# A megakernel of four gated attention and four gated feed-forward layers: decay table in one product per bank, and ScalarE's order in the gated experts' tiles

## Chip, cores and metric
One core of one Trainium2 chip runs the whole program in one launch. The metric is device time in microseconds (us) per execution; the figure of a kernel is the median of its timed runs. One further execution was taken by the hardware profiler; all rows come from that one.

## The reference, cut to what matters
The input x is 64 sequences of 64 tokens of 128 features (4096 tokens). Eight parts follow each other, every one of them x = x + tanh(gate) * part(layernorm(x)): four cross attentions ("x0" to "x3") on a context of the same size, and between them four feed-forward parts ("f0" to "f3"). Two of them matter here.

```python
# x0: 16 heads of 8 features; q from layernorm(x), k and v from the context
dist = abs(arange(S)[:, None] - arange(S)[None, :])        # S = 64
scores = einsum('bhqd,bhkd->bhqk', q, k) / sqrt(8) - time_decay * dist
out = einsum('bhqk,bhkd->bqhd', softmax(scores), v) @ wo + bo
# f0: a causal attention with rotary positions, then 8 experts, the best 2 of each token
g = silu(h @ w1[e].T) * (h @ w3[e].T)                      # 128 -> 256
out += (g @ w2[e].T) * weight[token, e]                    # 256 -> 128
```

## The kernel before, in words
The program has nine parts in a fixed order, and every engine (TensorE is PE, VectorE is DVE, ScalarE is ACT, GpSimd is POOL, SyncE is SP) has its own instruction stream, written out by hand with semaphores. After each part all engines meet at one semaphore (L2424, L2432, L2440, L2448), so a part starts when the last engine has ended the one before. Ahead of the first part each engine prepares constants; DVE's share is `prepare_vector` (L2790 ff), and the first part waits for it.

**Attention** (class Attention, used for x0, f0, x1 and x3). The 4096 tokens are 32 tiles of 128 rows (two sequences), four tiles to a group, eight groups. Scores of a tile are a matrix of 128 x 1024 (16 heads of 64 keys) over two PSUM banks; two such pairs of banks alternate. Tensor work of tile t, column c of group g, in order (`body`): `scores` of tile t+2, `turn` of tile t (eight transposes of the probabilities, L210), `values` of tile t-1 (32 small products, L222), and between them one projection of the next group or the output of the group before (L239 to L282). `scores` first waits for the keys of its group (`kblk`) and for the exponentials of tile t-2's scores, which frees the banks. In x0 it then puts the decay table into both banks: per bank two products of 128x128 identity by a 128x64 table, broadcast over eight heads to 512 columns, one for the table's high bits and one for its low bits (L192). These operands are of type fp32r, which keeps fewer bits of each number; the table is -|q-k| times the decay rate, in two parts so that none of its bits are lost. f0 puts its causal table the same way, one product per bank; x1 and x3 put none. Then come eight products of 64x64 by 512 columns, float32, that add the scores proper (L198).

DVE takes the row maxima (L434) and subtracts them (L436), ACT takes the exponential (L365) and copies the transposed probabilities out of PSUM (L358), DVE divides (L446, L448). Every group, ACT writes the keys of the next group (L343) and POOL spreads them over eight head blocks (L555, L558 eight times), which `scores` of the next group waits for.

**The gated experts' tiles** (class Gated). After routing, token rows lie in DRAM sorted by expert, in 71 tiles of 128 rows. Four engines run over them in step. PE in step j: `turn(j)` transposes the token rows (L946), `up(j-1)` multiplies by w1 and w3 (128 x 512, float32, L951), `turn_inner(j-2)` transposes the hidden rows in two halves (L958), `down(j-3)` multiplies by w2 (L966). Before `turn`, PE reads the tile's expert number from memory into a register. ACT in step j: `turned(j)` copies the transposed tokens (L1024), `turned_inner(j-2)` copies the transposed hidden rows (L1043), `silu(j-1)` takes the silu of one half of `up(j-1)` (L1030). DVE in step j: `hidden(j-1)` multiplies silu and the other half (L1186), `result(j-3)` weighs the result and forms the row numbers (L1195, L1198). POOL scatters the results to DRAM (L1258), SP fetches the sorted rows (L1276). All buffers between these steps are double, so a step waits for the one two tiles earlier.

ACT's order before, which the change touches (L1045 ff):

```python
for j in range(PAIR_TILES + 2):
    if j < PAIR_TILES:
        turned(j)
    if j >= 2:
        turned_inner(j - 2)
    if 1 <= j <= PAIR_TILES:
        silu(j - 1)
```

Of the kernel before, what the change touches and what calls it, by code (L numbers as in the profile page):

```python
# [18 lines left out]
I32 = mybir.dt.int32  # L19
ALU = mybir.AluOpType  # L20
# [3 lines left out]
P = 128  # L24
D = 128
B, S = 64, 64
# [7 lines left out]
HB = H // 2  # L34
# [13 lines left out]
HIGH = -4096  # L48
# [93 lines left out]
class Attention:  # L142
# [10 lines left out]
    def __init__(self, k, kind):  # L153
        self.k, self.kind = k, kind
        self.rope = kind == "f0"
        self.biases = {"x0": k.decay_parts, "f0": (k.causal,)}.get(kind, ())

        self.nq = nq = 2 if self.rope else 1
        self.s, self.past = k.signals(
            {n: GROUPS + 1 for n in ("stats", "rstd", "xn")}  # L160
            | {n: GROUPS for n in ("lnT", "hT", "aTp", "aT", "wo", "X")}
            | {n: nq * GROUPS for n in ("q", "QT", "k", "KT")} | {n: GROUPS for n in ("v", "V")}
            | {"kblk": 2 * GROUPS}
            | {n: TILES for n in ("scores", "shifted", "exp", "pv", "attn")} | {n: 2 * TILES for n in ("pT", "PT")}
            | {n: 0 if self.rope else 8 * GROUPS for n in ("ctx0", "ctx1")}
            | {f"{n}{g}": 16 * (kind == "x1") for n in ("half", "both") for g in range(GROUPS)})

        if self.rope:
            self.misc = {(0, "A"): "lnT", (0, "B"): "k", (0, "C"): "ks", (1, "A"): "q", (1, "B"): "qs",
                         (2, "A"): "v", (2, "B"): "aT", (3, "A"): "wo"}  # L170
        else:
            self.misc = {(0, "B"): "k", (0, "C"): "lnT", (1, "A"): "q", (1, "B"): "v", (2, "B"): "aT",
                         (3, "A"): "wo"}
# [5 lines left out]
    def tensor(self, pe):  # L179
# [4 lines left out]
        def scores(t, c, gp, g):  # L184

            pe.wait_ge(s["QT"], past["QT"] + (g + 1) * self.nq)
            pe.wait_ge(s["kblk"], past["kblk"] + 2 * g + 2)
            if not (isinstance(t, int) and t < 2):
                pe.wait_ge(s["exp"], past["exp"] + t - 1)
            for n in range(2):  # L190
                for i, table in enumerate(self.biases):
                    pe.matmul(k.bank[2 * (c % 2) + n], k.ident_r, table.unsqueeze(1).broadcast_to([P, HB, S]),  # L192
                              start=(i == 0), stop=False)
            for n in range(2):
                rows = slice(n * S, (n + 1) * S)
                for b in range(2):
                    at = c * P + b * S
                    last = pe.matmul(k.bank[2 * (c % 2) + n][b * S:(b + 1) * S, :],  # L198
                                     k.QT[gp][rows, at:at + S], k.Kblk[gp][rows, 2 * c + b, :, :],
                                     start=not self.biases, stop=True)  # L200
            last.then_inc(s["scores"], 1)

        def turn(t, c):
# [639 lines left out]
class Gated:  # L843
# [152 lines left out]
    def scalar(self, act):  # L996
        k, s, past = self.k, self.s, self.past

        def normalise(b):
            act.wait_ge(s["rstd"], past["rstd"] + b + 1)  # L1000
            if b >= self.RING:
                i = b % self.RING
                act.wait_ge(s[f"g_sent{i}"], past[f"g_sent{i}"] + 16 * 2 * self.BATCH * (b // self.RING))
            for c in range(self.BATCH):
                last = act.activation(self.rows(b)[:, c, 0:D], k.XH[:, b * self.BATCH + c, :], ACT.Copy,
                                      scale=self.batch("rstd", b)[:, c:c + 1])
            last.then_inc(s["g_rows"], 1)

        def turned_tokens(b):
            act.wait_ge(s["lnT"], past["lnT"] + b + 1)  # L1010
            at_least(act, s["logits"], b, past["logits"])
            for half in range(2):
                last = act.activation(self.at("hT")[:, half * GT:(half + 1) * GT], k.bank[half], ACT.Identity,
                                      scale=ATT_W(k.att_w, "ln2"))
            last.then_inc(s["hT"], 1)

        def exps(b):
            act.wait_ge(s["g_e"], past["g_e"] + b + 1)
            act.activation(self.batch("ex", b), self.batch("ex", b), ACT.Exp).then_inc(s["exp"], 1)

        def turned(j):
            act.wait_ge(s["xTp"], past["xTp"] + j + 1)
            at_least(act, s["up"], j - 1, past["up"])
            act.activation(self.at(f"xT{j % 2}"), k.bank[j % 2][:, 0:P], ACT.Identity, scale=ATT_W(k.att_w, "ln2"))\  # L1024
                .then_inc(s["xT"], 1)

        def silu(j):
            act.wait_ge(s["up"], past["up"] + j + 1)
            at_least(act, s["hid"], j - 1, past["hid"])
            act.activation(self.at(f"silu{j % 2}"), k.bank[2 + j % 2][:, 0:F0], ACT.Silu).then_inc(s["silu"], 1)  # L1030

        normalise(0)
        turned_tokens(0)
        for b in range(self.nb):
            if b + 1 < self.nb:
                normalise(b + 1)
            exps(b)
            if b + 1 < self.nb:
                turned_tokens(b + 1)
        def turned_inner(j):  # L1040
            act.wait_ge(s["pT"], past["pT"] + j + 1)
            at_least(act, s["y"], j - 1, past["y"])
            act.activation(self.at(f"hidT{j % 2}"), k.bank[4 + j % 2][:, 0:F0], ACT.Copy).then_inc(s["hidT"], 1)  # L1043

        for j in range(PAIR_TILES + 2):  # L1045
            if j < PAIR_TILES:
                turned(j)
            if j >= 2:
                turned_inner(j - 2)
            if 1 <= j <= PAIR_TILES:  # L1050
                silu(j - 1)


    def vector(self, dve):
# [1528 lines left out]
class Kernel:  # L2583


    def __init__(self, nc, ins, out, ctx):
# [5 lines left out]
        def sb(name, shape):  # L2592
            return ctx.enter_context(nc.sbuf_tensor(name, shape, F32))
# [31 lines left out]
        def ffn(name):  # L2625
# [21 lines left out]
        self.zero, self.gate, self.alpha = sb("zero", [P, 1]), sb("gate", [P, 4]), sb("alpha", [P, 1])  # L2647
        self.onesrow = sb("onesrow", [P, GT])
        self.top, self.rsum = sb("top", [P, 2 * H]), sb("rsum", [P, H])
        self.gates, self.decay, self.b2c = sb("gates", [P, 8]), sb("decay", [P, S]), sb("b2c", [P, D])[:, :]  # L2650
        self.bqs = {n: sb(f"bqs_{n}", [P, 1])[:, :] for n in ("x0", "x1", "x3")}
        self.wo = {n: sb(f"wo_{n}s", [P, D])[:, :] for n in ("x0", "x1", "x3")}
        self.bo = {n: sb(f"bo_{n}s", [P, D])[:, :] for n in ("x0", "x1", "x3")}
        self.wo["f0"] = ATT_W(self.att_w, "wo_f0")
        self.decay = self.decay[:, :]
        self.ident_r, self.causal, *self.decay_parts = (
            ctx.enter_context(nc.sbuf_tensor(n, [P, w], F32R))[:, :]
            for n, w in (("ident_r", P), ("causal_r", S), ("decay_high", S), ("decay_low", S)))
        self.wc, self.bc = sb("wc", [P, D])[:, :], sb("bc", [P, 2])
        self.blank = sb("blank", [P, MIX_ROW])[:, :]  # L2660

# [128 lines left out]
    def prepare_vector(self, dve):  # L2790

        for _ in range(2):
            dve.drain().then_inc(self.named["X"], 1)
        dve.wait_ge(self.s_gates, 1)
        dve.wait_ge(self.s_fold, 1)
        dve.memset(self.alpha[:, :], 0.1)
        dve.tensor_scalar(self.decay, CONST(self.const, "dist"), ROWS(self.rows, "decay"), None, ALU.mult)
        dve.tensor_copy(self.ident_r, CONST(self.const, "ident"))
        dve.tensor_copy(self.causal, CONST(self.const, "causal"))
        dve.drain()  # L2800
        split(dve, self.decay, self.tmp[:, 0:S], *self.decay_parts)
        dve.tensor_scalar(self.b2c, ROWS(self.rows, "b2_f2"), self.gates[:, 6:7], None, ALU.mult)
        dve.tensor_copy(self.wc, self.bank[3][:, 0:D])
        dve.tensor_tensor(self.bc[:, 0:1], self.bank[4][:, 0:1], ATT_W(self.att_w, "b2_x2"), ALU.add)
        for i, (n, g) in enumerate((("x0", 0), ("x1", 1), ("x3", 3))):
            dve.tensor_scalar(self.bqs[n], ATT_W(self.att_w, f"bq_{n}"), DK ** -0.5, None, ALU.mult)
            dve.tensor_scalar(self.wo[n], ATT_W(self.att_w, f"wo_{n}"), self.gates[:, g:g + 1], None, ALU.mult)
            dve.tensor_tensor(self.bo[n], self.bank[i][:, 0:D], ROWS(self.rows, f"bo_{n}"), ALU.add)
        dve.drain()
        for n, g in (("x0", 0), ("x1", 1), ("x3", 3)):  # L2810
            dve.tensor_scalar(self.bo[n], self.bo[n], self.gates[:, g:g + 1], None, ALU.mult)
        dve.tensor_scalar(self.bc[:, 1:2], self.bc[:, 0:1], D ** -0.5, None, ALU.mult)
        dve.tensor_scalar(self.alpha[:, :], self.alpha[:, :], self.gates[:, 7:8], None, ALU.mult)
        dve.drain().then_inc(self.s_prepared, 1)
# [14 lines left out]
```

## Time and profile before

| what | value |
|---|---|
| median of 3 runs | 1907.97 us |
| lowest, highest run | 1906.78, 1909.60 us |
| profiled execution, its own time | 1908.8 us |
| its span (first to last instruction) | 1906.5 us |
| busy share PE, DVE, ACT, POOL | 76%, 61%, 39%, 34% |
| mean granted TensorE clock | 0.863 of full |

The page lists times from the first instruction of the span. "PEld" is TensorE's weight load, which runs beside the products. The chain that ended last is followed back from the last instruction; it names for each moment the work that everything later hung on.

### The profile page before, as it was taken

How to read it: one execution, taken by the hardware profiler on the slowest of the kernel's cores; microseconds unless marked ns; L12 is line 12 of the kernel's file. 1: busy time of each engine (PE TensorE's matmuls, PEld its weight loads, DVE VectorE, ACT ScalarE, POOL GpSimd, SP SyncE). 2: the span in 40 equal slices, each digit the busy share in tenths (PEclk: the TensorE clock that was granted, in tenths of full speed). 3: DMA queues.
4: the chain of work that ended last, by engine and by line, in shares of the span. 5: the costliest groups of instructions: out<-in, count | busy, mean ns of one | idle time of the engine just before them, and what ended most of it. 6: DMA issues, size and time to landing. Idle time of an engine off the chain costs nothing.

```text
span 1906.5 us, 38460 instructions
## 1 busy us (share of the span) xinstructions
PE 1455.8 (76%) x12713; PEld 1045.2 (55%) x12713; DVE 1153.6 (61%) x3085; ACT 736.3 (39%) x1494; POOL 654.4 (34%) x771
## 2 busy tenths in 40 slices
PE   5999579886329983998529677997996404999997
PEld 3666345555315651666519543663664404888886
DVE  4777467775334443777506476885886882656664
ACT  2555134433105542665117442333664102444443
POOL 3333132330764453441454313663432142111111
PEclk9999789997559995999559896997999556999999
DMA  3029800000112213250031230000000013000000
GB/s 106 15 71 305 247 1 2 2 2 6 53 57 68 71 55 56 51 177 29 30 92 32 64 84 1 1 1 23 13 13 11 1 35 101 8 7 10 10 9 8
DMA packets 83613, 91.73 MB, mean 48 GB/s; under 512 B 7730, under 2 KB 69819, under 8 KB 82400
## 3 DMA queue, kind: packets, MB, share of 16 engines
q1 hardware_dynamic: 71808, 66.83, 12.0%
q0 software_dynamic: 11616, 22.44, 4.4%
q8 instruction: 111, 1.82, 0.4%
q14 instruction: 78, 0.64, 0.1%
HBM read 46.02 MB, written 44.46 MB: 47 GB/s over the span
## 4 chain that ended last, share of the span: by engine, by line
PE 52%; DVE 17%; POOL 9%; issue 8%; DVEq 6%; ACT 3%; DMA 3%; POOLq 1%; SPq 0%; ACTq 0%
PE psum L951 4%; PE psum L222 4%; PE psum L210 3%; PE psum L2028 3%; PE psum L198 3%; PE psum L1985 3%; PE psum L192 3%; PE psum L1986 3%; PE psum L1984 3%; PE psum L249 2%; POOL region_dram L1245 2%; DVE psum L436 2%; DVEq L435 2%; PE psum L1394 2%; PE psum L267 2%
## 5 line engine op out<-in xcount | busy, mean ns | idle before, releaser
L365 ACT ACTIVATE work<-psum 128x1024 f32<-128x1024 f32 x128 | 131.3, 1026 | 151.4 <-DVE psum L436 150.7
L434 DVE TENSOR_REDUCE top<-psum 128x16 f32<-128x1024 f32 x128 | 156.1, 1220 | 53.8 <-PE psum L198 53.4
L558 POOL TENSOR_SCALAR work<-work,const,zero 128x512 f32<-128x512 f32 x240 | 186.7, 812 | 0.0
L358 ACT ACTIVATE work<-psum 128x512 f32<-128x512 f32 x256 | 138.9, 595 | 115.2 <-PE psum L210 114.9
L436 DVE TENSOR_TENSOR psum<-psum,top 128x1024 f32<-128x1024 f32 x128 | 157.8, 1233 | 9.5
L198 PE MATMUL psum<-work 64*64 64x512 f32 x1024 | 149.7, 658 | 5.7 <-issue 3.2
L222 PEld LDWEIGHTS psum<-Vblk,work 128*64 128x64 f32 x4096 | 130.2, 138 | 41.4 <-issue 22.2
L222 PE MATMUL psum<-Vblk,work 128*64 128x64 f32 x4096 | 146.4, 224 | 5.1 <-DVE work L448 4.9
L210 PEld LDWEIGHTS psum<-const,work 128*128 128x128 f32 x1024 | 116.6, 143 | 60.8 <-issue 49.3
L619 POOL TENSOR_TENSOR rstd<-veps,minus_half 128x4 f32<-128x4 f32 x54 | 54.7, 1012 | 251.8 <-DVE veps L612 235.7
L210 PE MATMUL psum<-const,work 128*128 128x128 f32 x1024 | 139.4, 280 | 0.0
L2386 POOL DMA_INDIRECT out_dram<-work,arena_b x37 | 36.4, 983 | 274.1 <-DVE work L2338 272.3
L555 POOL TENSOR_TENSOR gate<-gate 128x1 f32<-128x1 f32 x32 | 6.9, 216 | 278.7 <-ACT work L343 172.1
L1984 PE MATMUL psum<-f_high,hx_high 128*128 (+1 forms) x259 | 99.3, 384 | 1.1 <-DVEq L112 1.1
L1258 POOL DMA_INDIRECT parts_dram<-work x71 | 69.4, 978 | 82.9 <-DVEq L1200 77.2
L1985 PE MATMUL psum<-f_low,hx_high 128*128 (+1 forms) x259 | 90.7, 350 | 0.0
L1986 PE MATMUL psum<-f_high,hx_low 128*128 (+1 forms) x259 | 90.6, 350 | 0.0
L2087 ACT ACTIVATE work<-psum 128x512 f32<-128x512 f32 x74 | 44.2, 598 | 112.0 <-PE psum L1986 112.0
L446 DVE RECIPROCAL rsum<-psum 128x16 f32<-128x16 f32 x128 | 32.3, 253 | 80.6 <-PE psum L222 80.6
L951 PE MATMUL psum<-arena_a,work 128*128 x142 | 80.8, 652 | 0.1
L2330 DVE TENSOR_TENSOR work<-work 128x512 f32<-128x512 f32 (+1 forms) x111 | 69.5, 626 | 16.4 <-issue 1.0
L2325 DVE TENSOR_TENSOR work<-psum,arena_b 128x512 f32<-128x512 f32 x74 | 51.2, 692 | 46.5 <-PE psum L1986 46.1
(416 smaller groups left out, 3393.7 us busy)
## 6 DMA issues: line engine op xcount, KB each, us to landing
region_dram<-X SPq DMA_DIRECT2D x16, 1152.0 KB, 12.2
work<-ctx_t_dram SPq DMA_DIRECT2D x32, 256.0 KB, 3.2
work<-region_dram SPq DMA_DIRECT2D x71, 72.0 KB, 1.9
X<-parts_dram POOLq DMA_DIRECT2D x16, 256.0 KB, 5.1
arena_b<-f_w_dram SPq DMA_DIRECT2D x2, 2048.0 KB, 12.9
arena_a<-f_w_dram SPq DMA_DIRECT2D x2, 1984.0 KB, 22.0
arena_a<-f_w_dram SPq DMA_DIRECT2D x2, 1536.0 KB, 13.3
mixed_dram<-blank SPq DMA_DIRECT2D x3, 900.0 KB, 11.0
```

The lines of the kernel that those rows point to most:

```text
L198: last = pe.matmul(k.bank[2 * (c % 2) + n][b * S:(b + 1) * S, :], k.QT[gp][rows, at:at + S], k.Kblk[gp][rows, 2 * c + b, :, :], start=not ...
L210: last = pe.transpose(k.bank[4 + half][:, p * P:(p + 1) * P], k.probs[c % 2][:, at:at + P], ident)
L222: last = pe.matmul(k.bank[6][b * S:(b + 1) * S, p * S:(p + 1) * S], k.PT[c % 2][:, p * P + b * S:p * P + (b + 1) * S], k.Vblk[gp][:, at:at ...
L358: act.activation(k.PT[c % 2][:, half * GT:(half + 1) * GT], k.bank[4 + half][:, :], ACT.Copy).then_inc(s["PT"], 1)
L365: act.activation(k.probs[c % 2][:, :].rearrange("p (h n) -> p h n", h=H), k.scores[c % 2], ACT.Exp).then_inc(s["exp"], 1)
L434: dve.tensor_reduce(top, sc, AX_X, ALU.max)
L436: dve.tensor_tensor(sc, sc, top.unsqueeze(2).broadcast_to([P, H, S]), ALU.subtract).then_inc(s["shifted"], 1)
L558: last = pool.tensor_scalar(k.Kblk[gp][:, :, h, :], src, CONST(k.const, "head")[:, h:h + 1], k.zero[:, 0:1], ALU.mult, ALU.add)
L951: pe.matmul(k.bank[2 + j % 2], self.at(f"xT{j % 2}"), k.arena_a[:, bass.ds(e * 2 * F0, 2 * F0)], start=True, stop=True).then_inc(s["up"], 1)
L1984: pe.matmul(out, x[0], k.w3_parts[0][:, bass.ds(at, cols)], start=True, stop=False)
L1985: pe.matmul(out, x[0], k.w3_parts[1][:, bass.ds(at, cols)], start=False, stop=False)
L1986: return pe.matmul(out, x[1], k.w3_parts[0][:, bass.ds(at, cols)], start=False, stop=True)
```

## The change
Two edits. In x0, the decay table of a bank is put by one product where there were two. Its stationary operand is a new matrix `rates` of 128 x 128 (rows 0 to 63 hold the high bits of the rate, rows 64 to 127 the low bits, each at the two columns that stand for the row's position), its moving operand `dist` is the table of distances, which has the same 64 rows twice. The two tables of the decay go, and DVE's preparation computes the rate's two parts, the matrix and the distances in their place. f0 keeps its causal table, x1 and x3 have none as before. In the gated experts' tiles, ACT's order in a step becomes turned(j), silu(j-1), turned_inner(j-2).

```diff
@@ Attention.__init__
-        self.biases = {"x0": k.decay_parts, "f0": (k.causal,)}.get(kind, ())
+        self.table = kind in ("x0", "f0")
@@ Attention.tensor, scores
             for n in range(2):
-                for i, table in enumerate(self.biases):
-                    pe.matmul(k.bank[2 * (c % 2) + n], k.ident_r, table.unsqueeze(1).broadcast_to([P, HB, S]),
-                              start=(i == 0), stop=False)
+                if self.kind == "x0":
+                    pe.matmul(k.bank[2 * (c % 2) + n], k.rates, k.dist.unsqueeze(1).broadcast_to([P, HB, S]),
+                              start=True, stop=False)
+                elif self.kind == "f0":
+                    pe.matmul(k.bank[2 * (c % 2) + n], k.ident_r, k.causal.unsqueeze(1).broadcast_to([P, HB, S]),
+                              start=True, stop=False)
@@ Gated.scalar
             if j < PAIR_TILES:
                 turned(j)
+            if 1 <= j <= PAIR_TILES:
+                silu(j - 1)
             if j >= 2:
                 turned_inner(j - 2)
-            if 1 <= j <= PAIR_TILES:
-                silu(j - 1)
@@ prepare_vector
-        dve.tensor_scalar(self.decay, CONST(self.const, "dist"), ROWS(self.rows, "decay"), None, ALU.mult)
+        high, both = self.rate[:, 0:1], self.rate[:, 1:2]
+        dve.tensor_scalar(high.bitcast(I32), ROWS(self.rows, "decay").bitcast(I32), HIGH, None, ALU.bitwise_and)
+        dve.tensor_copy(self.dist, CONST(self.const, "dist"))
         dve.tensor_copy(self.ident_r, CONST(self.const, "ident"))
         dve.tensor_copy(self.causal, CONST(self.const, "causal"))
         dve.drain()
-        split(dve, self.decay, self.tmp[:, 0:S], *self.decay_parts)
+        dve.tensor_copy(both[0:S], high[0:S])
+        dve.tensor_tensor(both[S:P], ROWS(self.rows, "decay")[S:P], high[S:P], ALU.subtract)
+        dve.drain()
+        ident = CONST(self.const, "ident")
+        dve.tensor_tensor(self.tmp[:, 0:S], ident[:, 0:S], ident[:, S:P], ALU.add)
+        dve.drain()
+        for half in range(2):
+            dve.tensor_scalar(self.rates[:, half * S:(half + 1) * S], self.tmp[:, 0:S], both, None, ALU.mult)
```

## Rows read from the trace of the kernel before

**Rows 1.** Windows: one group of x0, one of x3 (columns: see prediction).
```profile
162.70:184.20 21.50, 21.50 (x263) 14.37 (x261) 15.66 (x31) 12.01 (x19) 7.19 (x10) 1.00 1.11 299
1376.10:1394.60 18.50, 17.53 (x246) 11.73 (x248) 15.07 (x32) 11.91 (x18) 7.20 (x10) 1.00 0.05 15
```
**Rows 2.** Chain in order of time, one group of x0: start, us, what.
```profile
76.77 1.14 PE psum L192 x4
...
82.48 0.93 PE psum L192 x4
```
**Rows 3.** Timeline of x0: start, us, engine, line, operation, count, idle before.
```profile
77.28 0.40 PE L192 MATMUL psum<-decay_high,ident_r 128*128 128x512 f32 x1
...
77.51 0.40 PE L192 MATMUL psum<-decay_low,ident_r 128*128 128x512 f32 x1
...
81.79 6.02 POOL L558 TENSOR_SCALAR work<-work,const,zero 128x512 f32<-128x512 f32 x8
...
88.30 0.19 PEld L192 LDWEIGHTS psum<-decay_high,ident_r 128*128 128x128 f32 x1
```
**Rows 4.** Chain in order of time, start of x0.
```profile
26.33 2.08 PE psum L192 x4
28.40 1.62 PE psum L198 x8
...
42.77 1.12 PE psum L249 x2
43.89 0.88 PE psum L210 x8
```
**Rows 5.** Timeline of x0's first group: exponential, then transposes.
```profile
51.56 1.02 ACT L365 ACTIVATE work<-psum 128x1024 f32<-128x1024 f32 x1 [0.93 <-DVE psum L436]
...
53.11 1.09 PE L210 MATMUL psum<-const,work 128*128 128x128 f32 x8
```
**Rows 6.** Chain in order of time, start of x3, same place as rows 4.
```profile
1323.04 2.07 PE psum L249 x2
1325.11 1.64 PE psum L210 x8
```
**Rows 7.** DVE's preparation in the timeline: first replaced instruction, first unchanged one.
```profile
12.90 0.25 DVE L2797 TENSOR_SCALAR decay<-const,rows 128x64 f32<-128x64 f32 x1
...
14.31 0.29 DVE L2802 TENSOR_SCALAR b2c<-rows,gates 128x128 f32<-128x128 f32 x1
```
**Rows 8.** Line L946 (turn of each expert tile): durations, first and last start.
```profile
L946 PE MATMUL psum<-const,work x71: 272/300/475, 566.1 to 703.9; 128*128 128x128 f32 x71
```
**Rows 9.** Timeline of the expert tiles, two steps of the loop.
```profile
602.71 0.38 PE L958 MATMUL psum<-const,work 128*128 128x128 f32 x2
...
603.13 0.38 ACT L1043 ACTIVATE work<-psum 128x256 f32<-128x256 f32 x1 [0.91 <-PE psum L958]
...
603.41 0.38 ACT L1030 ACTIVATE work<-psum 128x256 f32<-128x256 f32 x1
...
603.83 0.42 DVE L1186 TENSOR_TENSOR work<-psum,work 128x256 f32<-128x256 f32 x1 [0.82 <-ACT work L1030]
...
605.42 0.14 PEld L946 LDWEIGHTS psum<-const,work 128*128 128x128 f32 x1 [0.27 <-issue]
...
605.69 1.12 PE L951 MATMUL psum<-arena_a,work 128*128 x2
...
606.64 0.38 PE L958 MATMUL psum<-const,work 128*128 128x128 f32 x2
```
**Rows 10.** Timeline of the expert tiles, two `turn_inner` with PE never idle between.
```profile
579.09 0.38 PE L958 MATMUL psum<-const,work 128*128 128x128 f32 x2
...
580.77 0.38 PE L958 MATMUL psum<-const,work 128*128 128x128 f32 x2
```
**Rows 11.** Timeline after the last product: POOL's scatters behind each other.
```profile
710.35 0.98 POOL L1258 DMA_INDIRECT parts_dram<-work  x1 [1.02 <-DVEq L1200]
711.78 0.98 POOL L1258 DMA_INDIRECT parts_dram<-work  x1 [0.46 <-issue]
```

More of the change, by code:

```diff
@@ L199, in scores @@
                                      k.QT[gp][rows, at:at + S], k.Kblk[gp][rows, 2 * c + b, :, :],
-                                     start=not self.biases, stop=True)
+                                     start=not self.table, stop=True)
             last.then_inc(s["scores"], 1)
@@ L2649, in __init__ @@
         self.top, self.rsum = sb("top", [P, 2 * H]), sb("rsum", [P, H])
-        self.gates, self.decay, self.b2c = sb("gates", [P, 8]), sb("decay", [P, S]), sb("b2c", [P, D])[:, :]
+        self.gates, self.b2c = sb("gates", [P, 8]), sb("b2c", [P, D])[:, :]
+        self.rate = sb("rate", [P, 2])
         self.bqs = {n: sb(f"bqs_{n}", [P, 1])[:, :] for n in ("x0", "x1", "x3")}
@@ L2654, in __init__ @@
         self.wo["f0"] = ATT_W(self.att_w, "wo_f0")
-        self.decay = self.decay[:, :]
-        self.ident_r, self.causal, *self.decay_parts = (
+        self.ident_r, self.causal, self.rates, self.dist = (
             ctx.enter_context(nc.sbuf_tensor(n, [P, w], F32R))[:, :]
-            for n, w in (("ident_r", P), ("causal_r", S), ("decay_high", S), ("decay_low", S)))
+            for n, w in (("ident_r", P), ("causal_r", S), ("rates_r", P), ("dist_r", S)))
         self.wc, self.bc = sb("wc", [P, D])[:, :], sb("bc", [P, 2])
```

## Prediction
> **What bounds the kernel now.** I went from the chain that ended last to the windows of the two stretches that the change touches, and from there to their timelines. A windows row gives the stretch, its length, then busy time of PE, PEld, DVE, ACT and POOL, PE's granted clock, DMA. In the first attention PE is busy for 21.50 of 21.50 us of a group, at full clock, while DVE has 15.66, ACT 12.01 and POOL 7.19 [rows 1]; the chain there names PE alone, with four table products in every tile [rows 2]. So PE time taken out of this stretch shortens the program, until another engine comes up. The same attention without any table, in x3, needs 18.50 us per group, with PE busy 17.53 [rows 1]: that is the floor set by the other engines.
>
> In the experts' tiles the chain names PE too, but the pace says otherwise. Seventy intervals from 566.1 to 703.9 are 1.97 us a tile [rows 8], and PE has done a step in 1.68 us when nothing held it (579.09 to 580.77) [rows 10]. What holds it is a loop over two steps, which the timeline lets one add up [rows 9]: `turn_inner` starts at 602.71 right behind `up`; ACT's copy of its result starts 0.42 later; silu, queued behind the copy although its own input has been there since before 603, starts 0.28 later (603.41); `hidden` on DVE 0.42 later (603.83, ends 604.25); PE, whose queue waits for it, gets to the next-but-one `turn` 1.59 after its start (605.42), to `up` 0.27 later, and `up` lasts 0.95 to the next `turn_inner` at 606.64. Sum 3.93 for two steps, 1.965 each: the measured pace.
>
> **The table, in steady groups.** Two of a tile's four products go, at 0.23 us each (77.28 to 77.51) [rows 3]; their weight loads lie beside other products, and the new ones have the same shape and type, so I take the same 0.23 for them. The four stand in the chain with 1.14, or 0.93 where the first hides [rows 2]; 0.46 goes in both cases, 1.86 per group: 21.5 becomes 19.6, still above the 18.5 of x3. What is late next: the keys that POOL spreads. They end at 87.81 and the next group's first table load starts at 88.30 [rows 3]; between them and the projection that starts them lies one table set, so PE comes at 87.84, just when they are there with a semaphore's delay. I charge 0.07 a group for it.
>
> **The table, tile by tile.** Tiles 7 to 31 are in PE-bound flow: 25 x 0.465 = 11.6, less 6 x 0.07 = 0.4. Tiles 4 to 6, in the first group, have no output products beside them, and there the exponential is near: it ends at 52.58 and the transposes start at 53.11 [rows 5]. By the second of these tiles 0.93 would be gained against a margin of 0.5, so I give these three 0.7 together instead of 1.4. Tiles 1 to 3 lie beside DVE's work: nothing. Tile 0 is on the path at the low clock, with 2.08 for its four [rows 4]: 1.04 goes, but the score products behind them (1.62) then meet less of the full clock; I take 0.7. Sum 12.6. Ends for it: 13.7 if nothing of that is lost (28 x 0.465 + 0.7), and 8 if the waits of x3 partly return (its floor would cap a group at 3.0, so it is not the limit; but coupled waits of 0.5 a group would cost 4).
>
> **DVE's preparation** is on the path before the first part. From the first replaced to the first unchanged instruction it takes 1.41 us [rows 7], for six instructions and four drains. The new one has nine instructions, three of them on a single column, and three drains. I take no change, ends -0.3 and +0.3.
>
> **ACT's order.** Silu then starts when `up` is done. The row of `up` ends at 605.69 + 1.12 = 606.81, 0.17 behind the start of `turn_inner`, plus 0.04 for the semaphore (as between silu's end 603.79 and 603.83): 0.21 in place of 0.42 + 0.28. The loop becomes 3.93 - 0.49 = 3.44, or 1.72 a tile; PE's own work is 1.68 [rows 10]. Both are so near that I take 1.71: 68 tiles (the first three are set by transfers and a table load) x 0.26 = 17.7, and 0.4 once at the end, where the last silu no longer waits for a copy. Sum 18.1. The copy comes 0.07 later than now; `down` uses it a whole step afterwards, so nobody waits. ACT has three instructions of 0.38 a tile [rows 9], and POOL's scatters follow each other at 1.43 [rows 11] and get a new input every 1.7. No transfer, no semaphore and no queue of SP is passed over. Ends: 1.68 gives 20; if PE's stream needs more than seen, 9.
>
> **Sum.** 12.6 + 18.1 = 30.7; 1908.8 for the profiled execution becomes 1878.1. It stood 0.8 above the median of 1907.97, so the forecast is 1877.5 for the median.
>
> **A clock rule.** At the start of x3, without tables, the projection at 1323.04 took 2.07 and the transposes after it 1.64; in x0, at the same place, 1.12 and 0.88 [rows 4, 6]: the level of 1.2 GHz there, of 2.4 here. What PE did before differs by two sets of four table products, which x3 spent idle. With half of them the clock may go either way. If it falls, 0.95 + 0.76 is lost, and the sum is 29.0. The Trainium skill (TensorE: Matmul & The Clock Gate, "Part 1: The HAM clock gate") says that the throttled clock is the default and that activity releases it, so that removing PE work can cost clock; by that rule the sum would be 29.0, by x0's rows alone 30.7. The trace agrees with it as far as rows 4 and 6 go.
>
> **Rivals.**
> (a) *Everything as summed*, 1873 to 1881. For it: both loops add up to what was measured. Chance 0.58.
> (b) *The clock falls once in x0's first group*, as in x1 and x3. 1879, inside the range. Chance 0.17.
> (c) *PE's instruction stream is the bound in the expert tiles*. From `hidden`'s end to `turn` are 1.17 us, to `up` 0.27 more [rows 9]; if most of that is PE's own handling of waits and the register read, a step can't be 1.71 but 1.84 (halfway between 1.71 and now): 68 x 0.13 = 9 less, 1886. Against it: the one step of 1.68 [rows 10], which held all of these instructions. Chance 0.14.
> (d) *Only the table or only the order works*: x0 is held by keys and exponentials at 20.6 a group in place of 19.6 (7 us less, 1884.5), or the new order gains nothing since another input was late (18.1 less, 1895.6). Chance 0.07.
> (e) *Slower*: with PE less full, its clock falls in x0's steady groups. At 1.2 GHz the same products took 2.07 for 1.12 [rows 4, 6], so a group of 19.6 would become 19.6 x 2.07/1.12 = 36, +16.6; two such groups of the seven use up the gain (1877.5 + 33 = 1910), seven give 1994. Against it: the new PE work, 19.6 us a group, leaves no pause. Chance 0.015.
> (f) *No change*: the table's products are hidden anyway and silu never was late. PE's full row and the sum of the loop speak against it. 1908, chance 0.015.
> The remaining 0.01 is for gains over 36.
>
> **The numbers.** The likeliest is (a), 1877.5. The range takes in (a), (b) and most of (c): 1872 to 1888. A measurement of this kernel can tell about 0.2% (4 us) from no change; 0.97 faster, 0.015 the same, 0.015 slower.
>
> **What would show it.** In the profile after: L192 x64 where x0 had 128, a group of x0 in 19.6 to 19.8 us with PE still full; the last score product of x0 about 12 us earlier; `turn`s 1.68 to 1.75 apart, and no longer in long and short pairs; silu starting 0.2 behind `up`, before the copy; `hidden` waiting for silu, and PE without the idle piece before L946. The projection near 30 us into x0 at 2.07 would mean (b); `turn`s at 1.8 and more with PE idle before them, (c); PE idle before the table products, (d).

## The result, and the profile after

| | before | after |
|---|---|---|
| median (4 runs each) | 1908.05 us | 1875.72 us |
| lowest to highest | 1906.78 to 1909.60 | 1875.35 to 1880.62 |
| profiled execution | 1908.8 | 1875.38 |
| its span | 1906.5 | 1873.5 |

The ratio is 0.9836, 95% interval 0.9823 to 0.9849. The forecast was 1877.5, range 1872 to 1888.

The stretches of the two profiled executions, cut at the end of x0's last score product, at f0's last output product, and at the first and the last `turn` of the expert tiles:

| stretch | before | after | difference |
|---|---|---|---|
| start to x0's last score product | 190.6 | 177.2 | -13.4 |
| f0's attention (not touched) | 257.6 | 253.0 | -4.6 |
| routing (not touched) | 117.9 | 118.6 | +0.7 |
| expert tiles, first to last `turn` | 137.8 | 121.2 | -16.6 |
| the rest | 1202.6 | 1203.4 | +0.8 |

**The first attention.** The windows of one group; columns as with [rows 1]:

```profile
78.70:98.30 19.60, 19.60 (x254) 12.80 (x253) 15.33 (x32) 11.91 (x19) 7.15 (x11) 1.00 0.05 15
```

PE is still full, 19.60 of 19.60. The chain in order of time, first at the start of x0 (to set beside [rows 4]), then in its first group and in a steady one (beside [rows 2]):

```profile
26.30 1.22 PE psum L192 x2
27.53 1.96 PE psum L201 x8
...
42.24 1.12 PE psum L252 x2
...
46.25 0.66 PE psum L192 x2
...
50.04 0.66 PE psum L192 x2
...
53.82 0.66 PE psum L192 x2
...
78.71 0.47 PE psum L192 x2
...
84.14 0.70 PE psum L192 x2
...
98.36 0.47 PE psum L192 x2
```

A set costs 0.66, or 0.47 where its first product hides, in place of 1.14 and 0.93: 0.46 to 0.48 less each time; the set behind the new keys (84.14) costs 0.70. From 78.71 to 98.36 a group is 19.65. The sets of the first group come 3.79 apart, so nothing of the gain is lost there. At the very start the set is 0.86 cheaper (1.22 for 2.08). The score products behind it took 1.96 where [rows 4] have 1.62; but e1 and e3 put the table by two products too and show 1.92 and 1.96 there, so this difference is not the change's.

**The expert tiles.** The source view of the line of `turn` (beside [rows 8]), then the timeline of two steps (beside [rows 9]):

```profile
L949 PE MATMUL psum<-const,work x71: 272/273/477, 548.9 to 670.1; 128*128 128x128 f32 x71
```
```profile
600.04 0.38 PE L961 MATMUL psum<-const,work 128*128 128x128 f32 x2
...
600.24 0.38 ACT L1033 ACTIVATE work<-psum 128x256 f32<-128x256 f32 x1 [0.64 <-PE psum L954]
...
600.52 0.38 ACT L1046 ACTIVATE work<-psum 128x256 f32<-128x256 f32 x1
...
600.66 0.42 DVE L1189 TENSOR_TENSOR work<-psum,work 128x256 f32<-128x256 f32 x1 [0.45 <-ACT work L1033]
...
601.71 0.38 PE L961 MATMUL psum<-const,work 128*128 128x128 f32 x2
...
602.26 0.14 PEld L949 LDWEIGHTS psum<-const,work 128*128 128x128 f32 x1
...
603.47 0.38 PE L961 MATMUL psum<-const,work 128*128 128x128 f32 x2
```

Silu (L1033) now starts 0.20 behind `turn_inner` (600.04 to 600.24) and ahead of the copy (L1046); it was 0.70. `hidden` starts 0.62 behind `turn_inner`, where it was 1.12; from there it is 1.60 to the next-but-one `turn` (602.26) and 1.21 on to its `turn_inner` (603.47). The loop is 3.43 for two steps, 1.715 each. The tiles come (670.1 - 548.9)/70 = 1.73 us apart, before 1.97.

### The profile page after: what moved, and what is told of

It reads as the page before. It is cut to its first block, busy times and chain, and to the rows that moved or that the text cites. A ratio compares the mean times of both kernels' runs of the same rounds, so it can differ in the third digit from the quotient of the medians.

```text
span 1873.5 us, 38334 instructions
## 1 busy us (share of the span) xinstructions
PE 1423.9 (76%) x12649; PEld 1028.0 (55%) x12649; DVE 1152.5 (62%) x3088; ACT 739.1 (39%) x1494; POOL 655.2 (35%) x771
## 4 chain that ended last, share of the span: by engine, by line
PE 52%; DVE 17%; POOL 9%; issue 8%; DVEq 6%; ACT 3%; DMA 3%; POOLq 1%; SPq 0%; ACTq 0%
PE psum L225 4%; PE psum L954 4%; PE psum L2031 4%; PE psum L213 3%; PE psum L201 3%; PE psum L1988 3%; PE psum L1987 3%; PE psum L1989 3%; PE psum L252 2%; POOL region_dram L1248 2%; DVE psum L439 2%; DVEq L438 2%; PE psum L1397 2%; PE psum L270 2%; PE psum L1405 2%
## 5 line engine op out<-in xcount | busy, mean ns | idle before, releaser
L449 DVE RECIPROCAL rsum<-psum 128x16 f32<-128x16 f32 x128 | 32.3, 253 | 79.4 <-PE psum L225 79.3
## 6 DMA issues: line engine op xcount, KB each, us to landing
region_dram<-X SPq DMA_DIRECT2D x16, 1152.0 KB, 12.6
```

## Experiments

In every kernel the pace of the tiles is taken as above: last `turn` less first, over 70. Unless said otherwise an edit is made to the changed kernel. "Its sharing runs" are runs of the kernel before, taken beside an experiment on the same chip.

### e1: the kernel before, once more
No edit.

> The kernel before, unchanged, for how much the second part (f0's attention, which the change doesn't touch) moves by itself: in the two profiles it took 256.4 us before (end of x0's last score product at 190.65 to f0's last output product at 447.06) and 251.8 after (177.24 to 429.07). Theory A, the clock's rises and falls lie otherwise from one execution to the next: this profile shows f0 at another figure than 256.4, by 1 us and more. Theory B, they lie the same way for the same program: 256.4 within 0.3. In both: 1908 total, x0's group 21.48, the expert tiles 1.97 apart.

1908.41 us (10 runs), ratio 1.0003 (0.9994 to 1.0013). f0's attention, measured by the ends of the last pieces of work as in the table above, took 255.9 against 257.6 in the first profile of the same program (the expectation gave 256.4 and 251.8, cut at the starts in the chain). Over all profiles of this study it took 257.6, 255.9, 258.9, 258.3 with x0's end or the tiles as before, and 253.0, 256.3, 256.2, 256.8, 256.3, 258.2, 257.2 in the others: no order by kernel, and a spread of 6 us. So f0 moves by itself. The windows over the whole of f0 for the shortest and the longest, the changed kernel and e2:

```profile
177.20:430.20 253.00, 203.65 (x2224) 124.69 (x2224) 168.13 (x354) 90.56 (x138) 73.31 (x113) 0.91 0.19 53
177.40:436.30 258.90, 208.78 (x2224) 125.81 (x2224) 168.62 (x354) 90.42 (x138) 72.86 (x113) 0.89 0.19 54
```

The same 2224 products took PE 5.1 us longer, at a granted clock of 0.89 for 0.91, and DVE's work 0.5; the other nine have 0.88 to 0.90. That fits theory A, though nothing here set the clock to try it. The changed kernel, run again (e9), had 256.3, so most of the 4.6 us between the two profiles above is no effect of the change: of the 33.0 between their spans, the two stretches that it touches hold 30.0.

The score products at the very start, in this kernel with two products per bank:

```profile
28.27 1.92 PE psum L198 x8
```

### e2: the table alone

```diff
             if j < PAIR_TILES:
                 turned(j)
-            if 1 <= j <= PAIR_TILES:
-                silu(j - 1)
             if j >= 2:
                 turned_inner(j - 2)
+            if 1 <= j <= PAIR_TILES:
+                silu(j - 1)
```

> Only the table's edit; ACT's order as before. Theory: x0 ends 13.4 us earlier, the expert tiles stay 1.97 apart (3.93 for two steps), and the total is 1908 less 13.4, less what f0's clock gives by where it falls (0 to 5): 1890 to 1895. Rival, that the two edits lean on each other: the tiles change their pace, or the gain is under 10.

1890.37 us, ratio 0.9913 (0.9892 to 0.9935). x0's last score product ended at 177.4, 13.3 earlier than before, and the tiles kept their old pace, (692.3 - 555.0)/70 = 1.96:

```profile
L949 PE MATMUL psum<-const,work x71: 272/300/476, 555.0 to 692.3; 128*128 128x128 f32 x71
```

### e3: ACT's order alone

The reverse: the kernel before with the two steps of ACT exchanged.

> Only ACT's order; the table by two products. Theory: x0 as before (21.48 a group), the tiles 1.73 apart in place of 1.97, the last tile's end 17 us earlier, total 1891 give or take 1 (f0 unshifted, so at its 256.4). Rival (the gain of the tiles came from somewhere else, as the earlier start): tiles over 1.8 apart.

1890.98 us, ratio 0.9907 (0.9891 to 0.9924). x0 ended at 190.6 as before; the tiles took the new pace, (688.4 - 566.8)/70 = 1.74. The chain at the start of x0 follows below the tiles' line:

```profile
L946 PE MATMUL psum<-const,work x71: 272/273/477, 566.8 to 688.4; 128*128 128x128 f32 x71
```
```profile
28.13 1.96 PE psum L198 x8
```

The two edits don't lean on each other: each moves its own stretch and leaves the other's as it was. Their medians sum to a gain of 35.4 (18.0 and 17.4 against the 1908.36 of their sharing runs); the changed kernel gained 32.3. The intervals of the single ratios reach some 4 us to either side, so this gap says nothing.

### e4: `down` ahead of `turn_inner` in PE's step

```diff
-            if 2 <= j <= PAIR_TILES + 1:
-                turn_inner(j - 2)
             if j >= 3:
                 down(j - 3, owner[j - 3])
+            if 2 <= j <= PAIR_TILES + 1:
+                turn_inner(j - 2)
```

> The changed kernel, and in PE's step of the expert tiles down(j-3) ahead of turn_inner(j-2), so that four products (0.45 us) lie between up and the wait for the hidden rows. Theory, that the changed kernel's tiles are held at 1.73 by what is left of the two-step loop (1.72 by its sum) and not by PE's work (1.68): the wait gets 0.45 of room, the tiles come 1.68 apart, total 3.4 us under the changed kernel's. Rival, that 1.73 is PE's own instruction stream: no change, within 0.5 us. A second rival: the copy of the turned hidden rows comes too late for down, which now needs it 0.22 us earlier: slower, 1.8 and more.

1883.18 us, ratio 0.9876 (0.9858 to 0.9893): slower than the changed kernel, tiles (680.7 - 553.1)/70 = 1.82 apart. The second rival came true. In the timeline:

```profile
591.37 0.38 ACT L1046 ACTIVATE work<-psum 128x256 f32<-128x256 f32 x1 [0.28 <-PE psum L961]
...
591.90 0.66 PEld L969 LDWEIGHTS psum<-arena_a,work 128*128 128x128 f32 x4 [0.42 <-issue]
...
592.90 0.14 PEld L949 LDWEIGHTS psum<-const,work 128*128 128x128 f32 x1 [0.17 <-issue]
```

The copy (L1046) ends at 591.75; `down`, which waits for it, loads at 591.90. The next `turn` loads at 592.90, 1.15 behind the end of the copy, after 0.17 without a weight load. With `hidden` as the wait it was 1.17 from its end (604.25 to 605.42 in [rows 9]). So the stretch kept its length although another wait opened it. That pointed at what lies in it: six pairs of load and product, two waits, and the read of the tile's expert number into a register.

### e5: the register read ahead of the wait

```diff
-        owner = {}
+        owner = {0: pe.value_load(self.owner(0), min_val=0, max_val=E0 - 1)}
         for j in range(PAIR_TILES + 3):
             if j < PAIR_TILES:
-                owner[j] = pe.value_load(self.owner(j), min_val=0, max_val=E0 - 1)
                 turn(j)
             if 1 <= j <= PAIR_TILES:
                 up(j - 1, owner[j - 1])
+            if j + 1 < PAIR_TILES:
+                owner[j + 1] = pe.value_load(self.owner(j + 1), min_val=0, max_val=E0 - 1)
             if 2 <= j <= PAIR_TILES + 1:
```

> The changed kernel, with PE's read of the next tile's expert number moved from behind the wait for the hidden rows (where it stood between down and turn) to ahead of it. Theory: of the 1.17 us that PE needs from the end of hidden to the next turn, the register read is a part that needn't wait for hidden; the stretch falls under 1.0, the two-step loop under PE's own 1.68, and the tiles come 1.68 to 1.70 apart: 2.5 to 3.5 us off the tiles' 121.2. Rival, that the changed tiles are held by the length of PE's whole instruction stream in a step, whatever its order: 1.73 stays, within 0.01. A second rival, that the read itself now stalls PE behind up: over 1.75.

1869.09 us, ratio 0.9805 (0.9788 to 0.9821). The tiles come (666.6 - 552.5)/70 = 1.63 apart, 7.1 us off the stretch, twice what was expected, and under the 1.68 that was taken for the floor. Source view and timeline:

```profile
L949 PE MATMUL psum<-const,work x71: 272/273/478, 552.5 to 666.6; 128*128 128x128 f32 x71
```
```profile
590.73 0.38 PE L961 MATMUL psum<-const,work 128*128 128x128 f32 x2
...
592.36 0.38 PE L961 MATMUL psum<-const,work 128*128 128x128 f32 x2
...
594.00 0.27 PE L961 MATMUL psum<-const,work 128*128 128x128 f32 x1
```

Steps are 1.63 and 1.64, one like the other. So PE's own work in a step is 1.635 at most, not the 1.68 that I had read from one interval, and neither PE's work nor the length of its stream held the changed kernel at 1.73. Both rivals fall.

### e6: ACT's part of the loop made 0.28 longer

```diff
             at_least(act, s["hid"], j - 1, past["hid"])
+            act.activation(k.hT[j % 2][:, 0:F0], k.bank[2 + j % 2][:, 0:F0], ACT.Silu)
             act.activation(self.at(f"silu{j % 2}"), k.bank[2 + j % 2][:, 0:F0], ACT.Silu).then_inc(s["silu"], 1)
```

> The changed kernel, and in each step of the expert tiles ACT takes the silu twice, first into a tile that nobody reads (0.28 us more ahead of hidden). Theory, a loop over two steps that was at 1.72 with PE's floor at 1.68: half of 0.28 comes on each tile, 1.86 apart, 9 us more. Rival, a loop over one step: 0.28 a tile, 2.0 apart, 19 us more. Rival, PE's stream or PE's work is the bound and hidden has room: 1.73 stays.

1885.54 us, ratio 0.9886 (0.9869 to 0.9902). The tiles come (682.2 - 552.2)/70 = 1.86 apart, 0.13 over the changed kernel's for 0.28 put into the loop: half, as a loop over two steps wants it. In the stretch it is 130.0 against 121.2, 8.8 us.

```profile
L949 PE MATMUL psum<-const,work x71: 272/289/476, 552.2 to 682.2; 128*128 128x128 f32 x71
```

### e7: no decay table

```diff
-        self.table = kind in ("x0", "f0")
+        self.table = kind == "f0"
...
-                if self.kind == "x0":
-                    pe.matmul(k.bank[2 * (c % 2) + n], k.rates, k.dist.unsqueeze(1).broadcast_to([P, HB, S]),
-                              start=True, stop=False)
-                elif self.kind == "f0":
+                if self.kind == "f0":
```

> The changed kernel without the decay table in the first attention (the term with time_decay is left out of its scores), for what lies under PE's bound there and for the clock at its start. Theory: the next bound is the one of x3, 18.5 us a group, so this gains 1.1 a group and not the 2.6 of the products that are left out: 7 to 9 us under the changed kernel in x0. The clock: at the projection near 42 us, the fourth piece of PE work after the start, PE is back at 1.2 GHz as in x3 (2.07 in place of 1.12), since the table products that kept it up are gone; rival, that it is the moment in the program and not the work before that decides: it stays at 1.12.

The kernel leaves out the term with the decay, so it computes something else; it is there for its times alone.

1871.48 us, ratio 0.9814 (0.9798 to 0.983). x0's last score product ended at 169.9, 7.3 before the changed kernel's. A steady group:

```profile
79.20:97.90 18.70, 17.50 (x244) 11.70 (x244) 15.09 (x32) 11.84 (x18) 7.11 (x11) 1.00 0.05 16
```

PE has 1.2 us of pause in it, as in x3 [rows 1], and a group is 18.8 (projections at 79.17 and 97.95): the floor under the changed kernel's 19.65 lies 0.85 below it, near the 18.5 of x3. And the clock went down at the start. The chain at the same place as [rows 4, 6], then the windows around it, first of this kernel, then of the changed one:

```profile
41.49 2.08 PE psum L249 x2
43.57 1.71 PE psum L210 x8
```
```profile
39.00:45.70 6.70, 4.51 (x24) 2.74 (x22) 3.25 (x3) 3.19 (x5) 3.43 (x5) 0.50 0.01 2
39.00:45.70 6.70, 4.86 (x72) 2.98 (x72) 3.92 (x4) 3.51 (x6) 4.92 (x7) 1.00 0.01 2
```

With one product per bank the projection took 1.12 at a granted clock of 1.00, with none 2.08 at 0.50. All ten profiles with table products, one or two per bank, have 1.12 or 1.13 there. The projection starts at nearly the same moment (41.49 here, 42.24 in the changed kernel), so it is the work before that decides, not the moment.

### e8: the early read with ACT's old order

The edit of e5, and ACT's order as in e2.

> The changed kernel with PE's register read ahead of the wait for the hidden rows, and ACT's order in the expert tiles as before the change (copy, then silu). This measures the read in the loop by itself: the old loop was 3.93 us over two steps. Theory: the read is some 0.4 us of the 1.17 between hidden's end and the next turn, so the loop becomes 3.5 and the tiles come 1.76 apart. Rival, that PE's queue was held by something else and the gain of the early read needs the new order too: 1.97 stays. If it comes under 1.68, the read alone was worth as much as the change of order.

1874.88 us, ratio 0.9826 (0.9801 to 0.9852). The tiles come (671.2 - 553.0)/70 = 1.69 apart, where 1.76 was expected: the read alone brings as much as the change of order, and a little more in this stretch (118.2 against 121.2). Against e2, from which it differs by the read alone, the stretch is 19.1 us shorter (137.3 there). The timeline, by the steps of [rows 9]:

```profile
600.14 0.38 PE L961 MATMUL psum<-const,work 128*128 128x128 f32 x2
...
600.56 0.39 ACT L1047 ACTIVATE work<-psum 128x256 f32<-128x256 f32 x1 [0.78 <-PE psum L961]
...
600.84 0.38 ACT L1034 ACTIVATE work<-psum 128x256 f32<-128x256 f32 x1
...
601.25 0.43 DVE L1190 TENSOR_TENSOR work<-psum,work 128x256 f32<-128x256 f32 x1 [0.44 <-ACT work L1034]
...
602.38 0.14 PEld L949 LDWEIGHTS psum<-const,work 128*128 128x128 f32 x1
```

0.42, 0.28 and 0.41 are as before; from `hidden`'s start to `turn` it is 1.13 where it was 1.59. The sum of the loop (the next `turn_inner` after that `turn` starts at 603.46) is 3.32 where it was 3.93, which is 1.66 a tile (the tiles come 1.69 apart) and already near PE's 1.635. Of the 0.61, 0.46 lies in the stretch with the read and 0.14 between `turn` and `turn_inner` (1.08 for 1.22).

### e9: the changed kernel, once more
No edit.

> The changed kernel once more, beside the one above on the same chip. Theory: 1875.7 within 2 us, x0 ending at 177.2, the tiles 1.73 apart, and f0's attention at another length than 253.0, by 1 us and more, as its clock falls at other places.

1879.16 us (4 runs, 1875.95 to 1881.36), ratio 0.9847 (0.9822 to 0.9872), profile at x0's end 177.7, tiles 1.73 apart, f0 256.3. The median lies 3.4 above the first measurement, more than I expected. The profiled execution (1875.95) is only 0.6 above the first one: the stretches that the change touches are the same to 0.5, f0's is 3.3 us longer, and what follows the tiles is 3.3 shorter. What made the other three executions longer isn't shown.

## Why the prediction was right
- **The table in steady groups.** PE-bound, 0.465 a tile and 19.6 a group forecast; 0.47 and 19.65 measured. The charge of 0.07 a group for the keys was 0.04 (0.70 for a set behind the keys, 0.66 elsewhere).
- **The table in the first group.** Here a step failed: I gave tiles 4 to 6 half their gain, as the exponential ended 0.5 us ahead of the transposes [rows 5]. They gained all of it (3.79 apart). The exponential at 51.56 belongs to a tile whose transposes come one step later: scores run two tiles ahead of `turn`, so its margin was not 0.5 but over 4. What needs it sooner is the table set two tiles on, which needs its banks; that set starts at 55.29 in the chain, so there were 2.7 of room there too. I had paired two neighbours in time without asking which tile each of them served.
- **Tile 0.** 0.7 forecast: 1.04 for the set, less a loss on the score products. The set brought 0.86. The score products took 1.96; against the 1.62 of [rows 4] that leaves 0.52, against the 1.92 and 1.96 of e1 and e3 it leaves 0.82 and 0.86. The loss that I charged is not seen once the old table is measured again. Sum for x0: 12.6 forecast, 13.4 measured (e2: 13.3).
- **DVE's preparation.** No change forecast, ends -0.3 and +0.3. From its first instruction to the first statistics of x0 DVE took 4.68 us (12.68 to 17.36), before 4.49 (12.88 to 17.37): 0.2 more, inside the ends. What it waits for was there 0.2 earlier in the second profile, so between these two profiles it doesn't show.
- **ACT's order.** 17.7 in the tiles forecast, 16.6 measured (e3: 16.2 against the first profile's 137.8); 0.4 for the last silu forecast, 0.5 found (11.5 us from the last `turn` to the end of POOL's waits, at 715.45 in the chain, then 11.0, at 681.06). The loop gave 1.72 and the tiles came at 1.73. The step that was off is that I took 1.71, from a floor of 1.68: the loop alone decided (e5, e6), and the floor was 1.635. Both errors are small and the second had no effect. One sign of the prediction didn't come: the steps are still long and short (1.67 and 1.76 in the lines above); they are even only in e5.
- **The clock.** It didn't fall at x0's start (granted 1.00); e7 shows that it does with no table (0.50). What the Trainium skill says (TensorE: Matmul & The Clock Gate, "Part 1: The HAM clock gate"), that activity releases the throttled clock, agrees with the two: 1.12 with two products in a tile, 2.08 with none. Rival (b) was real, and half the table was enough to avoid it.
- **Rival (c)**, PE's stream: as put (1.84) it didn't happen. But its suspicion about the stretch of 1.17 us was right in part. The register read in it was in the loop, and taking it out is worth 7 us more (e5) or, with ACT's old order, as much as the new order (e8).
- **The total.** 30.7 forecast; 13.4 + 16.6 + 0.5 = 30.5 by the stretches. The medians show 32.3 and, measured again, 30.6 against the 1909.79 of its sharing runs; the untouched parts, which move by several us between executions, are in both. That the stretches meet the forecast to 0.2 is in part luck: x0 gave 0.8 more than forecast and the tiles 1.1 less. The mechanisms are not luck: e2 and e3 show each gain in its own stretch, and e5, e6 and e8 move the loop from three sides.

## What to carry to other kernels
Where an engine looks nearly full but its steps come in long and short pairs, add up the loop from its wait to its next wait, over as many steps as there are buffers: the sum gave the pace to 0.02 us where the loop alone decided (0.03 in e8, close to PE's own work), and what is taken from or put into any member comes back divided by the number of steps, until PE's own work is reached. Put each instruction of a queue in the order in which its inputs come, and put what waits for nothing (a register read) ahead of the wait, not behind it. Before charging a margin between two rows, find out which tile each serves. The kernel of e5 beats both: 1869.09 us.

## What the runs showed of the hardware
- PE's register read costs some 0.46 us of its stream, or more: moved ahead of the wait, it shortened the stretch from `hidden`'s start to the next `turn` from 1.59 to 1.13 (e8), where PE's own products already set the end of it.
- PE does a step of nine load and product pairs (float32) in 1.635 us (e5); in the interval of 1.68 of [rows 10] the second `turn_inner` had still waited for its hidden rows (its first weight load came at 580.68, 0.06 behind `hidden`'s end at 580.62).
- TensorE's clock at x0's start hangs on what PE did before: granted 0.50 from 39.00 to 45.70 with no table products (e7), 1.00 with one per bank, and the projection there took 2.08 and 1.12.
- Untouched stretches moved by themselves from one profiled execution to the next: f0's attention between 253.0 and 258.9 us, what follows the last `turn` between 1196.0 and 1203.4. In f0 the shortest had a granted clock of 0.91 over the whole part and 203.7 us of PE work, the four of over 257.5 had 0.88 to 0.89 and 208.0 to 209.0; DVE's work stayed within 168.0 to 169.1. That the clock is the cause fits these rows, but wasn't tried and stays open.
